# Pairing the down-projection accumulation groups, joining gate and up, and running the QKV filler in every attention step

### What does this kernel compute?

```python
x = x + attn(layernorm(x), W_qkv, b_qkv, W_out, b_out)      # x: (8, 2048, 1024)

def ffn(x, Wr, Wg, Wu, Wd, Sg, Su, Sd):                      # D = 2048, E = 8
    scores = softmax(xt @ Wr)
    topk_w, topk_idx = top_k(scores, 2); topk_w = topk_w / (topk_w.sum(-1, keepdims=True) + 1e-20)
    g = silu(einsum('th,ehd->etd', xt, Wg)); u = einsum('th,ehd->etd', xt, Wu)
    out_all = einsum('etd,edh->eth', g * u, Wd)
    out = sum(out_all[topk_idx, tok, :] * topk_w[..., None], axis=1)
    return out + (silu(x @ Sg) * (x @ Su)) @ Sd
x = x + ffn(layernorm(x), ...)
```

### Which lines change?

The change has three parts. The generator that projects the next pair is called in all 32 steps (it has 24 parts and a closing piece, the mean subtraction of K). The down-projection is emitted in 4 operations of 2 accumulation groups (8 matmuls) each, with the two additions behind them. And the gate and up groups become one operation of 16 matmuls.

```diff
-                if nxt is not None and (qb * NG + g) % 4 != 3:
+                if nxt is not None:
                     next(nxt, None)
...
     def emit_wd(e_idx, s, t, par, tpar):
-        for hc in range(FC):
-            ppar = hc % 3
+        for hc0 in range(0, FC, 2):
             builders = []
-            for kd in range(NKD):
-                builders.append(lambda e, kd=kd, hc=hc, par=par, tpar=tpar, ppar=ppar: e.matmul(
...
+            wres = []
+            for hc in (hc0, hc0 + 1):
+                ppar = hc % 3
+                wres.append(f"py{ppar}")
+                for kd in range(NKD):
+                    builders.append(lambda e, kd=kd, hc=hc, par=par, tpar=tpar,
+                                    ppar=ppar: e.matmul(
+                        out=py[:, ppar, 0:TAU],
+                        lhsT=wd_sb[:, par, kd, hc * 128:(hc + 1) * 128],
+                        rhs=tbuf[:, tpar, kd, :],
+                        start=(kd == 0), stop=(kd == NKD - 1)))
             sc.op("tensor", builders,
                   reads=[f"wd{par}"] + [f"tbuf{tpar}_{kd}" for kd in range(NKD)],
-                  writes=[f"py{ppar}"])
-            sc.op("vector", [lambda e, hc=hc, t=t, ppar=ppar: e.tensor_tensor(
...
+                  writes=wres)
+            for hc in (hc0, hc0 + 1):
+                ppar = hc % 3
+                sc.op("vector", [lambda e, hc=hc, t=t, ppar=ppar: e.tensor_tensor(
+                    out=x[:, hc, t * TAU:(t + 1) * TAU], in0=x[:, hc, t * TAU:(t + 1) * TAU],
+                    in1=py[:, ppar, 0:TAU], op=AluOpType.add)],
+                    reads=[f"py{ppar}", f"x{hc}_{t}"], writes=[f"x{hc}_{t}"])
...
-                    sc.op("tensor", gb, reads=[f"wg{par}"] + xnr, writes=[f"pg{gpar}"])
-                    sc.op("tensor", ub, reads=[f"wu{par}"] + xnr, writes=[f"pu{gpar}"])
+                    sc.op("tensor", gb + ub, reads=[f"wg{par}", f"wu{par}"] + xnr,
+                          writes=[f"pg{gpar}", f"pu{gpar}"])
```

More of the change, by code:

```diff
@@ L714, in emit_wd @@
     def emit_wd(e_idx, s, t, par, tpar):
-        for hc in range(FC):
-            ppar = hc % 3
+        for hc0 in range(0, FC, 2):
             builders = []
-            for kd in range(NKD):
-                builders.append(lambda e, kd=kd, hc=hc, par=par, tpar=tpar, ppar=ppar: e.matmul(
[L720 to L723, removed]
+            wres = []
[9 more added lines that the diff above has]
+                        start=(kd == 0), stop=(kd == NKD - 1)))
             sc.op("tensor", builders,
                   reads=[f"wd{par}"] + [f"tbuf{tpar}_{kd}" for kd in range(NKD)],
-                  writes=[f"py{ppar}"])
-            sc.op("vector", [lambda e, hc=hc, t=t, ppar=ppar: e.tensor_tensor(
-                out=x[:, hc, t * TAU:(t + 1) * TAU], in0=x[:, hc, t * TAU:(t + 1) * TAU],
-                in1=py[:, ppar, 0:TAU], op=AluOpType.add)],
-                reads=[f"py{ppar}", f"x{hc}_{t}"], writes=[f"x{hc}_{t}"])
+                  writes=wres)
[5 more added lines that the diff above has]
+                    reads=[f"py{ppar}", f"x{hc}_{t}"], writes=[f"x{hc}_{t}"])
     load_slab(NE, 0, 0, split_first=True)
```

### What did one profiled run look like?

The page is one execution under the profiler, slowest core; times in us unless marked ns, Lnnn a source line. Parts: engine busy times, 40 slices in busy tenths (PEclk is TensorE's granted clock), DMA queues, the critical chain, the costliest instruction groups (busy, mean ns, idle before and its releaser), DMA issues.

```text
span 4360.6 us, 49036 instructions; the slowest of 8 cores (4345.1 to 4360.6 us)
## 1 busy us (share of the span) xinstructions
PE 3850.9 (88%) x17869; PEld 1674.6 (38%) x18176; DVE 1984.4 (46%) x3185; ACT 1017.4 (23%) x1405; POOL 174.1 (4%) x207
## 2 busy tenths in 40 slices
PE   3677777777529999999999999999999999999999
PEld 0222323222114444444444444444444444444444
DVE  4423232231543345555555555555555555555555
ACT  2365656658301110111111110111111111111110
POOL 2100000000210000000000000000000000000000
PEclk7788889888759999999999999999999999999999
DMA  2200000000032132122212221221222132113212
GB/s 79 41 8 8 8 8 1 8 1 1 0 50 38 30 49 38 31 35 44 39 30 38 43 37 30 49 39 30 32 46 39 30 49 39 30 30 49 39 30 78
DMA packets 110589, 141.71 MB, mean 32 GB/s; under 512 B 2707, under 2 KB 84756, under 8 KB 110356
## 3 DMA queue, kind: packets, MB, share of 16 engines
q0 software_dynamic: 103392, 121.66, 17.4%
q1 hardware_dynamic: 6964, 16.89, 1.1%
HBM read 251.81 MB, written 8.39 MB: 60 GB/s over the span
## 4 chain that ended last, share of the span: by engine, by line
PE 69%; issue 1%; DVE 1%; DMA 1%; POOL 0%; DVEq 0%; POOLq 0%
PE pg L748 23%; PE pu L753 23%; PE py L719 23%; DMA wds<-sd 1%; DVE mrow L652 0%; PE pbm L654 0%; DVE m_rep L657 0%; DVE x L727 0%; POOL wgs L221 0%; POOL wus L221 0%; DVEq L109 0%; POOLq L213 0%
## 5 line engine op out<-in xcount | busy, mean ns | idle before, releaser
L748 PE MATMUL pg<-xn,wgs 128*128 128x512 bf16 x4503 | 1090.4, 382 | 20.0 <-DMA wgs<-sg 12.6
L753 PE MATMUL pu<-xn,wus 128*128 128x512 bf16 x4512 | 1082.2, 380 | 15.1 <-DMA wds<-sd 10.1
L719 PE MATMUL py<-tbuf,wds 128*128 128x512 bf16 x4530 | 1013.6, 379 | 4.2
L761 ACT ACTIVATE sgscr<-pg 128x512 f32<-128x512 f32 x576 | 344.0, 597 | 2704.9 <-PE pg L748 2704.8
L765 DVE TENSOR_TENSOR umscr<-pu,m_rep 128x512 f32<-128x512 f32 x512 | 354.3, 692 | 1121.6 <-PE pu L753 1121.6
L727 DVE TENSOR_TENSOR x<-x,py 128x512 f32<-128x512 f32 x1152 | 767.5, 685 | 135.9 <-PE py L719 134.1
L748 PEld LDWEIGHTS pg<-xn,wgs 128*128 128x128 bf16 x4608 | 453.1, 98 | 565.8 <-issue 30.1
L753 PEld LDWEIGHTS pu<-xn,wus 128*128 128x128 bf16 x4608 | 452.2, 98 | 559.0 <-issue 19.0
L719 PEld LDWEIGHTS py<-tbuf,wds 128*128 128x128 bf16 x4608 | 450.5, 98 | 544.4 <-issue 28.4
L506 ACT ACTIVATE PTs<-pS 128x1024 bf16<-128x1024 f32 x512 | 492.8, 1020 | 308.3 <-PE pS L492 307.8
L771 DVE TENSOR_TENSOR tbuf<-sgscr,umscr 128x512 bf16<-128x512 f32 x512 | 354.5, 692 | 54.2 <-DVE umscr L765 1.4
(11 more groups left out here) (89 smaller groups left out, 1172.4 us busy)
## 6 DMA issues: line engine op xcount, KB each, us to landing
wgs<-wg POOLq DMA_DIRECT2D x32, 1024.0 KB, 8.3
wus<-wu POOLq DMA_DIRECT2D x32, 1024.0 KB, 12.0
wds<-wd POOLq DMA_DIRECT2D x32, 1024.0 KB, 7.9
y<-x SPq DMA_DIRECT2D x4, 2048.0 KB, 6.9
x<-x_in SPq DMA_DIRECT2D x1, 6144.0 KB, 22.5
wq<-wqkv POOLq DMA_DIRECT2D x8, 768.0 KB, 7.3
wgs<-sg POOLq DMA_DIRECT2D x4, 1024.0 KB, 9.4
wus<-su POOLq DMA_DIRECT2D x4, 1024.0 KB, 14.5
```

Source lines behind the costliest of these rows:

```text
L719: builders.append(lambda e, kd=kd, hc=hc, par=par, tpar=tpar, ppar=ppar: e.matmul(out=py[:, ppar, 0:TAU], lhsT=wd_sb[:, par, kd, hc * 128: ...
L748: gb.append(lambda e, kc=kc, mc=mc, t=t, par=par, gpar=gpar: e.matmul(out=pg[:, gpar, 0:TAU], lhsT=wg_sb[:, par, kc, mc * 128:(mc + 1) * 128],
L753: ub.append(lambda e, kc=kc, mc=mc, t=t, par=par, gpar=gpar: e.matmul(out=pu[:, gpar, 0:TAU], lhsT=wu_sb[:, par, kc, mc * 128:(mc + 1) * 128],
L761: sc.op("scalar", [lambda e, gpar=gpar: e.activation(out=sgscr[:, gpar, :], in_=pg[:, gpar, 0:TAU], func=AF.Silu)], reads=[f"pg{gpar}"], w ...
```

### How long did it take before?

| | us |
|---|---|
| time, median of 2 runs | 4510.61 (4362.73 and 4658.49) |
| the profiled execution | 4362.1 |
| its span (slowest core; the 8 lie between 4345.1 and 4360.6) | 4360.6 |
| TensorE matmul busy | 3850.9 (88%) |
| VectorE busy | 1984.4 (46%) |
| ScalarE busy | 1017.4 (23%) |
| mean granted TensorE clock, as a share of full | 0.937 to 0.940 |

### Faster or slower?

Run time went up by 9.7%.

The changed kernel took 4786.64 us (median of 11 runs) against 4510.61 us (median of 10). The ratio is 1.097 with a 95% interval of 1.0955 to 1.0984: 9.7% slower. In part of the executions of any of these kernels the cores of one die ran at a lower granted clock; the ratios leave those out, and what remains is 4361 to 4363 us before and 4783 to 4787 us after. The profiled execution after took 4798.1 us; its rows are of core 7, the slowest.

The account below looks back on a forecast made before the run. TensorE was taken as the limit where most time goes, with pairs making it wait for VectorE's adds. 4362 + 480 - 50 = 4792 us, predicted as 4790 us, with 8 chances in 10 for 4710 to 4950.

Parts of the forecast that it names:

- A pause of 1.11 us: Down-projection: from the second pair on, TensorE waits through drain, add start, add and way back, 1.1 us, three times a round.
- 432 pauses, 480 us: Down-projection: three pauses a round in 144 rounds, 432 x 1.11 = 480 us lost.
- The clock holds in the pauses: Down-projection: granted clock expected to hold, as the output projection's thinner load ran at 0.99.
- Joining gate and up costs nothing: Gate and up matmuls: silu comes 1.7 us later, but both banks are double buffered, so nothing waits: 0.
- About 50 us gained in attention: Attention: shorter waits for K and VectorE, and three fillers a pair under the block boundary's normalisation, together about 50 us less.
- The strongest way to the other side: Down-projection: adds return banks in time, pairs cost nothing, only attention's gain is left, about 4310 us; no separate chance given.

### Why was the prediction right?

The forecast was 4790 us, and 4786.6 us were measured, 9.7% slower than before. The main cause of the measured outcome is that the down-projection was issued in pairs of accumulation groups over only three PSUM banks. A pair needs two banks, and one of them is always a bank of the pair just issued, whose add VectorE may start only when that pair's eighth matmul has signalled. TensorE then waits for the add with nothing to do, three times in each of 144 rounds. With the pairs undone alone the kernel took 4294.6 us; with the pairs kept and a fourth bank it took 4301.8 to 4305.2 us. The forecast had this cause and its size; it put two smaller terms too low, and they nearly cancelled.

- **A pause of 1.11 us, the sum of the last matmul's drain 0.17, the start of the add 0.11, the add 0.69 and the way back 0.14.** It measured 1.10 us: pairs 2.83 us apart for 1.73 us of matmuls, 0.94 us of it as recorded idle time and 0.16 us as the end of the last matmul. All four terms were read in the trace of before, where the add was followed by a small operation that waited on VectorE in the same way.
- **432 pauses, 480 us.** TensorE waited 433 times for the add, 408.8 us in all, to which the ends of the matmuls add 432 x 0.16 = 69 us: 478 us. The difference between the changed kernel and the one with the pairs undone was 492 us, so the term was some 12 us too small. The traces place nearly all of it outside the pauses, in the seven rounds in which the next expert's gate weights are broadcast: the two adds of the last pair stand ahead of the broadcast's first VectorE operation, so it took 8.8 us for 8.0, and the half-clock matmuls behind it lasted 5.3 us for 3.6. Over the seven rounds that is 11 us. How long the half clock lasts there is not a matter of the pairs alone: behind the same broadcast the matmuls stayed at half clock for 2.7 to 6.2 us in the kernels measured.
- **The clock holds in the pauses.** It did. In a down-projection of the changed kernel TensorE was busy for 7.27 of 10.10 us at a granted clock of 1.00, that is at 2.4 GHz. The output projection of before, with 32 matmuls in 12 us at 0.99, had been the right stretch to read it from. Once the expert loop was under way, the clock fell only at its seven broadcasts of gate weights, in the kernel before as in the changed one. Beside it stands a rule that would have added more loss: the Trainium skill, page "TensorE: Matmul & The Clock Gate", section "A second HAM failure mode: psum-queue depth-cycling", tells of a kernel whose short idle times between matmul groups that cycle through PSUM banks made the clock swing between its two levels. The trace here does not agree, although its groups cycle through banks with a pause of 1.1 us after every 1.7 us.
- **Joining gate and up costs nothing.** Silu came 1.7 us later, and no matmul waited for it. With the projection parts in every attention step and the joined operations the kernel took 4294.6 us, with the parts in every step alone 4297.6 us.
- **About 50 us gained in attention.** It measured 65 us: with the parts in every step alone the kernel took 4297.6 us against 4362 us before. The sources named were there. Scores waited 19.4 us less for K at the boundaries of head pairs, and the output projection waited 12.7 us for VectorE instead of 24.3. Of the six parts that a head pair's last query block gave up, which made that block 5.0 us shorter, three now fall under block boundaries: from exp to exp these took 6.88, 5.71 and 5.71 us in both kernels, so there the parts are free. The other three still cost 0.9 to 1.3 us each. What was put at nothing without a reason is the clock, which the forecast had looked at only for the pauses of the down-projection. From the first exp to the last its granted mean rose from 0.87 over 927 us to 0.92 over 860 us, and two intervals of each pair, in which it used to be at half for 4.2 and 3.7 us, became 2.2 and 0.5 us shorter with 2.0 and 1.9 us at half; over seven pairs that is about 19 us, enough for the missing 15. That the denser matmuls caused the shorter half-clock stretches is argued from their coming together, not tried.

A part under a boundary can be seen in the timeline of the changed kernel:

```profile
362.67 0.61 PE L429 MATMUL pS<-wq,xn 128*128 128x128 bf16 x8
362.80 0.63 ACT L542 ACTIVATE rz<-lnscr 1x512 bf16<-1x512 f32 x1
...
363.21 0.61 PE L492 MATMUL pS<-Qs,Kts 64*128 64x512 bf16 x4
```

The projection part (L429) and the next block's scores (L492) run while ScalarE is busy with the normalisation.

The strongest way to the other side, adds that return the banks in time and a total near 4310 us, is what the fourth bank made real: 4301.8 to 4305.2 us. That the sum came within 4 us is luck: 12 us too little of loss and some 15 us too little of gain cancelled.

What was missed came later, in an expectation. With a signal after each group and both banks still waited for ahead of the pair, about 4415 us were expected and 4479.5 us measured. The first add of a round stood behind two products of 0.69 us each on VectorE, so the first pause was 0.79 us and not 0.25.

### What carries over to other kernels?

Before joining operations to save synchronisation, count buffers against the new grain: with pairs, three banks are one too few, and a fourth brought back all but 7 to 10 of the 492 us. A pause of a producer on its own consumer costs the drain of the last matmul, the consumer's start, its whole duration and the way back, and these can be read from any place in the old trace where the two engines already take turns. Then look at what stands ahead of the consumer's instruction in its queue at that moment. And ask of the clock in every stage that the change makes denser or thinner, not only in the one under study.

The Trainium skill, page "Perfetto Trace Analysis", section "Optimizing Tensor Performance", advises to rotate independent matmul groups through different PSUM banks so that emptying one overlaps the next group's matmuls; the runs agree, and add that the rotation must be counted in the units in which signals are given.

### What did the runs show of the hardware?

Pauses of 1.1 us after every 1.7 us of matmuls, three in a row, left the granted clock at 1.00. In the kernel before, the stretch of the gate's broadcast, with single matmuls of 0.37 us spread over some 8 us behind waits for VectorE, had a granted clock of 0.81 and was followed by matmuls at 0.50 (in the rows: length, busy time of TensorE's matmuls, its weight loads, VectorE, ScalarE and GpSimd, granted clock, DMA share and GB/s):

```profile
3010.00:3018.40 8.40, 3.67 (x23) 1.27 (x20) 5.56 (x9) 0.00 (x0) 0.75 (x1) 0.81 0.72 126
3018.00:3022.00 4.00, 3.67 (x9) 1.35 (x11) 0.69 (x1) 0.00 (x0) 0.00 (x0) 0.50 0.08 16
```

The two kinds of stretch differ in the load between the pauses; where between them the clock begins to fall was not tried.

In attention, too, the clock stood between its two levels on average: 0.87 before, and 0.92 once the same projection parts came without empty steps between them.
